# A mixture-of-experts stage with stationary weight blocks, a ring of twelve pair lists and no fences

### Which function is being tuned?

```python
# x: (16, 256, 256), 4096 tokens of 256; w0, w1: (8, 256, 512); wo: (8, 512, 256)
gate_logits = jnp.einsum('ble,en->bln', x, gate_kernel)
top_k_weights, top_k_indices = jax.lax.top_k(gate_logits, 2)
softmax_probs = jax.nn.softmax(top_k_weights, axis=-1)
weights = jnp.zeros_like(gate_logits).at[b_idx, l_idx, top_k_indices].set(softmax_probs)
layer_mult = jax.nn.silu(jnp.einsum('ble,neh->blnh', x, w0_kernel)) * jnp.einsum('ble,neh->blnh', x, w1_kernel)
intermediate = jnp.einsum('blnh,nhe->blne', layer_mult, wo_kernel)
output = jnp.einsum('blne,bln->ble', intermediate, weights)
# final: x + tanh(g_ffn) * output, x being the residual stream after attention
```

### Which lines change?

The up projections swap operands: a block of 128x128 of w0 or w1 is stationary and the 128 tokens of the gathered tile stream, so a product is 128 columns wide and comes out transposed; 12 matmuls of 512 columns become 48 of 128. The four transposes of `hid` and their PSUM bank go, and `hid` is split from SBUF. The first matrix is signalled by itself (`gate_done`). The ring has 12 slots in place of 6, VectorE's copy of the pairs stands last in a step, GpSimd's fences ahead of gather and scatter go, its loop is unrolled, and there are 71 tiles in place of 72.

```diff
-TILES = NTOK * TOPK // P + NE
+TILES = NTOK * TOPK // P + NE - 1
...
-        RING = 6
+        RING = 12
...
-        ITER = TILES // RING
+        ITER = -(-TILES // RING)
...
-            if isinstance(it, int) and not 0 <= it < ITER:
+            if isinstance(it, int) and not (0 <= it < ITER and it * RING + k < TILES):
...
                 ba, bb = bank[2 * (kk % 2)], bank[2 * (kk % 2) + 1]
-                for c in range(KC):
-                    th, tl = gTh[:, kk % 2, c * P:(c + 1) * P], gTl[:, kk % 2, c * P:(c + 1) * P]
-                    w = [m[:, bass.ds(ex + c, 1), :].squeeze(1) for m in (w0h, w0l, w1h, w1l)]
-                    nc.tensor.matmul(ba[:, :], th, w[0], start=(c == 0), stop=False)
-                    nc.tensor.matmul(ba[:, :], th, w[1], start=False, stop=False)
-                    nc.tensor.matmul(bb[:, :], th, w[2], start=(c == 0), stop=False)
-                    nc.tensor.matmul(bb[:, :], th, w[3], start=False, stop=False)
-                    nc.tensor.matmul(ba[:, :], tl, w[0], start=False, stop=(c == KC - 1))
-                    last = nc.tensor.matmul(bb[:, :], tl, w[2], start=False, stop=(c == KC - 1))
-                last.then_inc(s["up_done"], 1)
+                for dst, mh, ml, full in ((ba, w0h, w0l, "gate_done"), (bb, w1h, w1l, "up_done")):
+                    for f in range(HC):
+                        rows = slice(f * P, (f + 1) * P)
+                        for c in range(KC):
+                            th, tl = gTh[:, kk % 2, c * P:(c + 1) * P], gTl[:, kk % 2, c * P:(c + 1) * P]
+                            wh, wl = (m[:, bass.ds(ex + c, 1), rows].squeeze(1) for m in (mh, ml))
+                            nc.tensor.matmul(dst[:, rows], wh, th, start=(c == 0), stop=False)
+                            nc.tensor.matmul(dst[:, rows], wh, tl, start=False, stop=False)
+                            last = nc.tensor.matmul(dst[:, rows], wl, th, start=False, stop=(c == KC - 1))
+                    last.then_inc(s[full], 1)
...
-            if at := tile_at(it, k, 1):
-                i, kk, n = at
-                wait(pe, "hid_done", n + 1)
-                wait(pe, "hT_lo", n)
-                for c in range(HC):
-                    last = nc.tensor.transpose(bank[5][:, c * P:(c + 1) * P], hid[kk % 2][:, c * P:(c + 1) * P], ident)
-                last.then_inc(s["hT_ps"], 1)
...
-                wait(act, "up_done", n + 1)
+                wait(act, "gate_done", n + 1)
...
-                wait(act, "hT_ps", n + 1)
+                wait(act, "hid_done", n + 1)
                 wait(act, "down_done", n - 1)
-                nc.scalar.activation(hTh[:, kk % 2, :], bank[5][:, :], ACT.Copy).then_inc(s["hT_hi"], 1)
+                nc.scalar.activation(hTh[:, kk % 2, :], hid[kk % 2], ACT.Copy).then_inc(s["hT_hi"], 1)
...
         def vector_tile(dve, it, k):
             V = nc.vector
+            if at := tile_at(it, k, -1):
+                i, kk, n = at
+                wait(dve, "gT_hi", n + 1)
+                V.tensor_tensor(gTl[:, kk % 2, :], bank[4][:, 0:KC * P], gTh[:, kk % 2, :], ALU.subtract).then_inc(s["gT_lo"], 1)
+            if at := tile_at(it, k, 0):
+                i, kk, n = at
+                wait(dve, "silu_done", n + 1)
+                wait(dve, "up_done", n + 1)
+                wait(dve, "hT_lo", n - 1)
+                V.tensor_tensor(hid[kk % 2], sg[kk % 2], bank[2 * (kk % 2) + 1][:, :], ALU.mult).then_inc(s["hid_done"], 1)
+            if at := tile_at(it, k, 1):
+                i, kk, n = at
+                wait(dve, "hT_hi", n + 1)
+                V.tensor_tensor(hTl[:, kk % 2, :], hid[kk % 2], hTh[:, kk % 2, :], ALU.subtract).then_inc(s["hT_lo"], 1)
             if at := tile_at(it, k, -3):
...
                 wait(dve, "scattered", (n - RING + 1) * 16)
                 V.tensor_copy(pair[:, kk, :], lst[:, bass.ds(col, 1), :].squeeze(1)).then_inc(s["pair_done"], 1)
-            if at := tile_at(it, k, -1):
...
-            if at := tile_at(it, k, 0):
...
-                wait(dve, "hT_ps", n - 1)
...
-            if at := tile_at(it, k, 1):
...
-                V.tensor_tensor(hTl[:, kk % 2, :], bank[5][:, :], hTh[:, kk % 2, :], ALU.subtract).then_inc(s["hT_lo"], 1)
...
-                wait(pool, "gather_go", n)
-                Q.tensor_tensor(fencep[:, 0:1], mhalf[0:1, 0:1], mhalf[0:1, 0:1], ALU.add).then_inc(s["gather_go"], 1)
                 Q.indirect_dma_start(xg[:, kk % 2, :], None, xn_dram.ap(), bass.IndirectOffsetOnAxis(pair[:, kk, 0:1], 0)).then_inc(s[f"gathered{kk % 2}"], 16)
...
                 wait(pool, "scattered", n * 16)
-                wait(pool, "scatter_go", n)
-                Q.tensor_tensor(fencep[:, 1:2], mhalf[0:1, 0:1], mhalf[0:1, 0:1], ALU.add).then_inc(s["scatter_go"], 1)
                 Q.indirect_dma_start(out, bass.IndirectOffsetOnAxis(pair[:, kk, 0:1], 0), yw[:, kk % 2, :], None,
                                      compute_op=ALU.add).then_inc(s["scattered"], 16)
...
-            run_tiles(pool, gpsimd_tile)
+            for n in range(-RING, TILES + RING):
+                gpsimd_tile(pool, n // RING, n % RING)
```

More of the change, by code:

```diff
@@ L130, in flamingo @@
         yw = o
-        fencep = sb("fencep", [1, 2], f32)
         fence = sb("fence", [1, 1], f32)
@@ L149, in flamingo @@
                  "route1 route2 edelta wsplit wsplit_hi "
-                 "tables list_back pair_done gathered0 gathered1 gT_ps gT_hi gT_lo up_done silu_done hid_done hT_ps hT_hi hT_lo "
-                 "down_done y_done scattered gather_go scatter_go").split()
+                 "tables list_back pair_done gathered0 gathered1 gT_ps gT_hi gT_lo gate_done up_done silu_done hid_done hT_hi hT_lo "
+                 "down_done y_done scattered").split()
         s = {n: sem(n) for n in names}
@@ L920, in vector_tile @@
                 V.tensor_copy(pair[:, kk, :], lst[:, bass.ds(col, 1), :].squeeze(1)).then_inc(s["pair_done"], 1)
-            if at := tile_at(it, k, -1):
-                i, kk, n = at
-                wait(dve, "gT_hi", n + 1)
-                V.tensor_tensor(gTl[:, kk % 2, :], bank[4][:, 0:KC * P], gTh[:, kk % 2, :], ALU.subtract).then_inc(s["gT_lo"], 1)
-            if at := tile_at(it, k, 0):
-                i, kk, n = at
-                wait(dve, "silu_done", n + 1)
-                wait(dve, "hT_ps", n - 1)
-                V.tensor_tensor(hid[kk % 2], sg[kk % 2], bank[2 * (kk % 2) + 1][:, :], ALU.mult).then_inc(s["hid_done"], 1)
-            if at := tile_at(it, k, 1):
-                i, kk, n = at
-                wait(dve, "hT_hi", n + 1)
-                V.tensor_tensor(hTl[:, kk % 2, :], bank[5][:, :], hTh[:, kk % 2, :], ALU.subtract).then_inc(s["hT_lo"], 1)
         @block.vector
```

### What does the profiler show before the change?

One profiled execution on the slowest core, in us unless ns is written; L12 is line 12 of the kernel. 1 busy time (PEld: TensorE's weight loads), 2 busy tenths in 40 slices (PEclk: granted clock), 3 DMA queues, 4 the chain that ended last, 5 costly groups with the idle time before them and its releaser, 6 DMA issues. The chain is left out here.

```text
span 1086.6 us, 28769 instructions
## 1 busy us (share of the span) xinstructions
PE 941.8 (87%) x8720; PEld 697.4 (64%) x8721; DVE 717.1 (66%) x1988; ACT 551.4 (51%) x1579; POOL 657.8 (61%) x811
## 2 busy tenths in 40 slices
PE   6899999999899899999989981888888888888894
PEld 6678877677677777767767761555555555555552
DVE  6579899999999999999999884333332323332331
ACT  3477766666666666666666650333333333333331
POOL 2756676786777687678677744355555555555553
PEclk9899999999999999999999995899999999999998
DMA  6121212122122121212212111132222232222332
GB/s 217 48 63 34 81 55 81 29 63 74 28 76 61 44 66 54 82 28 64 72 28 71 57 37 40 34 50 49 48 48 48 48 48 48 48 48 42 51 52 25
DMA packets 84426, 60.91 MB, mean 56 GB/s; under 512 B 44498, under 2 KB 76834, under 8 KB 84386
## 3 DMA queue, kind: packets, MB, share of 16 engines
q1 hardware_dynamic: 68514, 41.44, 13.4%
q0 software_dynamic: 15872, 18.95, 10.8%
HBM read 36.90 MB, written 18.42 MB: 51 GB/s over the span
## 5 line engine op out<-in xcount | busy, mean ns | idle before, releaser
L603 ACT ACTIVATE e<-bank,nmx 128x77 f32<-128x77 f32 x512 | 124.1, 329 | 160.2 <-DVE nmx L743 160.2
L920 DVE COPY pair<-lst 128x2 int32 x72 | 12.2, 170 | 252.6 <-DMA out_dram<-o,pair 247.6
L678 ACT ACTIVATE xTh<-bank 128x256 f16<-128x256 f32 x72 | 27.6, 383 | 241.1 <-PE bank L517 241.1
L1061 POOL TENSOR_TENSOR qt<-qs,cst 128x256 f32<-128x256 f32 x128 | 96.9, 775 | 66.6 <-DVE adr L909 40.5
L1116 POOL DMA_INDIRECT out_dram<-o,pair x72 | 114.2, 1586 | 37.3 <-issue 34.9
L1073 POOL TENSOR_TENSOR ql<-qp,qh 128x512 bf16<-128x512 f32 x64 | 82.1, 1283 | 65.2 <-ACT qh L628 64.9
L504 PE MATMUL bank<-w0h,xTh 128*128 x144 | 55.6, 386 | 52.0 <-DVE xTl L924 51.5
L408 PE MATMUL bank<-cst,e 128*77 128x128 f32 x512 | 84.7, 288 | 17.5 <-ACT e L603 17.4
L749 DVE TENSOR_TENSOR pTl<-bank,pTh 77x512 bf16<-77x512 f32 x128 | 86.7, 677 | 15.2 <-ACT pTh L595 15.1
L1115 POOL TENSOR_TENSOR fencep<-mhalf 1x1 f32<-1x1 f32 x72 | 13.2, 184 | 137.1 <-ACT o L694 118.9
L595 ACT ACTIVATE pTh<-bank 77x512 f16<-77x512 f32 x128 | 77.3, 604 | 35.8 <-PE bank L408 35.7
(11 more groups left out here) (211 smaller groups left out, 3319.7 us busy)
## 6 DMA issues: line engine op xcount, KB each, us to landing
stage<-in_L_ffn_w_kernel_dram SPq DMA_DIRECT2D x32, 256.0 KB
kbd<-kst SPq DMA_DIRECT2D x128, 38.5 KB, 2.2
xin<-in_x_dram SPq DMA_DIRECT2D x16, 256.0 KB
stage<-in_L_ffn_wo_kernel_dram SPq DMA_DIRECT2D x16, 256.0 KB
xres<-in_x_dram SPq DMA_DIRECT2D x16, 256.0 KB, 2.7
out_dram<-xres SPq DMA_DIRECT2D x16, 256.0 KB, 2.2
xn_rows<-xn SPq DMA_DIRECT2D x16, 256.0 KB, 2.3
cin<-in_ctx_dram SPq DMA_DIRECT2D x16, 77.0 KB
```

The source lines that it names most:

```text
L603: last = nc.scalar.activation(e[:, j % 2, cols], bS[j % 2][:, cols], ACT.Exp, bias=nmx[:, j % 2, h:h + 1])
L1061: Q.tensor_tensor(qt2[:, a, :], qs[:, 1 - a, :], cst[:, col:col + S], ALU.mult).then_inc(s["qt2_done"], 1)
```

### How long did it take before?

| | |
|---|---|
| median of three executions | 1088.14 us (1086.9 to 1088.53) |
| the profiled execution, span | 1086.6 us |
| TensorE busy over the span | 941.8 us (87%) |
| VectorE, ScalarE, GpSimd busy | 717.1, 551.4, 657.8 us |
| tile stage | the last 400 us or so of the span |
| granted TensorE clock, 700 to 1060 us | 1.00 |
| four transposes of `hid` (L525), start to the start of the down products | 800.62 to 801.06 us |

### What happened to the run time?

The edit cost 9.7% of the run time.

The changed kernel takes 1192.55 us (median of four executions, 1191.64 to 1194.41), the kernel before 1088.31 us in the same series: a ratio of 1.0967, 95% interval 1.095 to 1.0984. It is slower by 9.7%; I had forecast 1019 us.

A forecast was written before the change was run, and what follows sets the result against it. Array (4.26 us) and scatters (about 4.2) were to bound a tile, 4.5 us with bubbles instead of 5.44: 0.94 times 67 is 63 us, plus 5 for a tile, 1 to 2 for fences, about 69; 1019 us, range 996 to 1052.

The forecast's parts named there:

- the charge for TensorE's queue of weight loads: Tile stage, per tile: 32 computed addresses, 1.7 us, and two table loads of 0.3 us, mostly hidden; 0.3 us of bubbles.
- The strongest way to the other side: Tile stage: address work not hidden, 1.7 and 0.6 us on 4.26, 6.6 us a tile, about 1165 us; slower given 0.05.
- The columns: Up products: 128 columns with a weight load each take 0.055 to 0.06 us, 48 of them 2.6 to 2.9 us.
- The ring: Tile stage: ring of twelve and copy last remove VectorE's scatter wait, behind which the first up product waits 0.72 us.
- the tile less: Tile stage: one tile fewer saves 5 us.
- the fences: End of the tile stage: dropping the fences saves 1 to 2 us.
- The next bound: Tile stage: array at 4.26 us, scatters at about 4.2, with 0.3 of bubbles 4.5 us a tile instead of 5.44.
- the restart: Scatters in the tile stage: without the fence, 0.2 to 0.4 us to start again after 3.9 us, about 4.2.
- removing the transposes of `hid`: TensorE in the tile stage: four transposes less take 0.44 us off 4.70, leaving 4.26 us a tile.

### Why was the prediction wrong?

It said 1019 us, a gain of 69; the kernel took 1192.55, a loss of 104.

**The main cause.** The 48 narrow up products of a tile need 32 weight addresses computed from the expert's register, where the 12 wide ones needed 8, and TensorE's queue can't hide them. With the loop of tiles written out in both, the change takes 1167.19 us, and 1040.43 us with just these addresses fixed (the output is then another): 126.8 us, 1.79 us a tile. The trace shows each computation as 32 to 60 ns in the queue of the weight loads. Two of them stand between groups of three products that need 0.165 us of columns, and a group then takes 0.22 to 0.33. With 512 columns a product, 0.217 us, there was room for them. It is the number of addresses behind narrow products and not the turned operands: with the new ring and the up products in their old orientation the kernel took 1036.4 us, and 1207.4 with the same products cut into 48.

**The step that failed** was the charge for TensorE's queue of weight loads. I had added up 1.7 us of addresses and 0.6 us of table loads a tile, and let only 0.3 us of it come out as bubbles. The runs show 2.4. With no address and no table load the fastest tiles took 4.22 us, what the array needs; the changed kernel with its loop written out took 6.65. Of the difference 1.29 us lie among the up products, 40 ns for each of 32 addresses (3.97 us against 2.68 with fixed addresses). Another 0.65 lie ahead of the down products (0.88 against 0.22, again with fixed addresses) and 0.45 ahead of the next up products (0.56 against 0.11 with the table loads gone too).

Before, the queue was ahead of the array, 1.5 us at one table load, and that lead came with wide products. I let the work be hidden as before and changed the width. A queue that needs longer than the array has no lead, and then everything in it is paid: the addresses between the products, and the table loads too. With the up addresses fixed and the table loads in place the gap ahead of the down products closed; the one ahead of the up products did not, 0.47 us at the median against 0.11.

The strongest way to the other side that I had named, an address work that isn't hidden, 1.7 and 0.6 us on top of 4.26, 6.6 us a tile and 1165 us, was the mechanism that came true: 6.65 us a tile and 1167 us with TensorE's loop written out. I gave that side 0.05. That its sum came so close has luck in it: the addresses were priced too high (1.7 against 1.29), the table loads with what follows them too low (0.6 against 1.1).

**The columns: right.** Narrow products with weight loads of their own were forecast at 0.055 to 0.06 us from attention's 77-column products, and stand about 0.055 us apart within a group; with fixed addresses all 48 do, at 0.167 us a group. The Trainium skill, on the page "TensorE: Matmul & The Clock Gate" (section "Wait — 56ns, not 53.3ns?"), states 55.6 ns from start to start for back-to-back matmuls of 128 columns at the full clock. The trace agrees, here with a weight load for each product.

**The ring: right in kind.** The wait of VectorE for a scatter, 243 us in 360 before, is gone. With the ring of twelve, the order of VectorE, the missing fences, the written-out GpSimd loop and the 71 tiles alone, and the old up products, the kernel took 1036.4 us, 0.952 of before. VectorE's wait was then 0.5 us in 300. No run took the parts of this bundle apart, so the 5 us forecast for the tile less and the 1 to 2 for the fences stay unmeasured. On top of it the turned products cost 156.1 us: 126.8 for the addresses, 25.4 for TensorE's loop, 4.0 for the rest.

**The next bound: mis-sized.** I had 4.5 us a tile, with array and scatters at 4.2 to 4.3. The array was right (4.22). With no address and no table load on TensorE the turned products reached 4.76 us a tile in the mean and 1036.4 us, the same as the old products with the new ring. Scatters that wait for each other start 4.59 us apart even without the fence, where I had 4.2; with the 3.9 us to the landing that I had counted, that leaves 0.7 for the restart, not 0.2 to 0.4. Before, the last scatters stood 4.6 us apart with the fence in between. So removing the transposes of `hid`, 0.44 us of TensorE, brought no time even where addresses were free. In the kernel with fixed up addresses and the loop written out the mean of 65 tiles behind 700 us is 4.82 us, 0.32 over my 4.5, which in 67 tiles makes the 21.4 us between 1019 and 1040.4. Besides the scatters there are gathered rows that come late: TensorE waited for them for 6.9 us between 700 and 1000 us.

**The loop: not in the sum at all.** Writing out TensorE's tile loop brought 25.4 us (1192.55 to 1167.19). The branch that closes it takes 3.7 us at each of three returns, where it took 0.2 before. With what follows each return, three tiles took 10.8 to 11.6 us where the loop's others take 6.92: 12.5 us in all. The other 13.0 us are 0.27 us for each of the loop's 48 tiles, 6.92 in it against 6.65 outside; no run shows where these come from.

The loop body went from 6 tiles to 12 and from 30 products a tile to 62. By the traces it is its length in instructions that goes with the slow return. Between two branches the traces record 537 instructions of TensorE in the kernel before, 1060 with the ring part alone, and 1545 with nothing computed, which has the same 62 products a tile; all three returned in 0.2 us. With 1729 (fixed up addresses), 2113 (the changed kernel) and 2220 (the old products cut narrow) it took 3.4 to 3.9 us. Computed addresses and table loads alone don't do it, since the first two kernels have them in the loop. The pages count what the instruction queue moved (packets, MB, share), in the kernel with nothing computed and in the changed one:

```profile
q8 instruction: 34, 0.56, 0.2%
```

```profile
q8 instruction: 71, 1.16, 0.4%
```

In the first this queue moved no packet between 788 and 964 us, while TensorE's loop ran; in the second it moved one every 10 us or so, and two within 5 us of each return. So the program of a long body is fetched again in every round. The Trainium skill has the rule on the page "Runtime: NRT & Kernel Launch" (section "Instruction fetch mechanics"): "A taken branch whose target isn't in the current 2-page window forces a DMA fetch of the target page before execution can continue". The traces agree on the fetch and the stall, and here they begin between 1545 and 1729 recorded instructions.

So the 173.6 us from 1019 to 1192.6 split into 126.8 for the addresses, 25.4 for the loop and 21.4 for the bound behind them. They are steps from one run to the next and add up by construction; the first and the last rest on a single execution at 1040.43 us.

### What carries over to other kernels?

When a change cuts products into narrower ones, count what TensorE's queue has to do for each beside the product itself: computed addresses, table loads, waits. Add it up against the columns of the same stretch, and if the queue's sum is larger, charge all of it, the table loads that used to be free included; a lead in the trace of before belongs to the widths of before. Addresses that depend on data are best attached to few, wide operands. And look at how the body of a loop grows: beyond some length, here between 1545 and 1729 recorded instructions, its return costs microseconds.

### What did the runs show of the hardware?

Once the queue has no lead, a computed address costs TensorE about 40 ns (1.29 us for 32 of them), close to the 32 to 60 ns that the records show for the operation itself. A value loaded from SBUF into a register takes 0.3 us, and 1.0 us pass from the start of such a load to the first product that uses it.

The branch back over a long body takes 3.4 to 3.9 us instead of 0.2, and more follows where the array had been fast. In the run with fixed up addresses the first return leaves TensorE idle for 4.16 us; the clock drops in this gap, and six products and a second gap of 2.09 us follow. Windows of TensorE ahead of the return, in the gap and behind it (length, busy us of PE, PEld, DVE, ACT, POOL, granted clock, DMA share, GB/s):

```profile
788.00:793.60 5.60, 5.30 (x73) 4.78 (x70) 2.69 (x6) 2.70 (x7) 2.68 (x3) 1.00 0.40 65
794.00:797.90 3.90, 0.00 (x0) 0.00 (x0) 1.01 (x3) 0.43 (x2) 2.56 (x2) 0.76 0.34 48
798.00:805.00 7.00, 4.91 (x45) 4.64 (x46) 0.00 (x0) 0.00 (x0) 0.00 (x0) 0.50 0.10 24
```

Behind the gap the granted clock stands at 0.50, the level of 1.2 GHz, for the next up products, which then stand 0.107 us apart instead of 0.055. The two gaps and the lower clock together make up the three tiles of 12.5 to 13.4 us, and writing out the loop brought it 22.3 us, 7.4 a return if all of it is put down to the returns.
